# Two of ten score additions to GpSimd in the first attention, and preparation work put in another order

## The edit

In the first attention the score's own 0.2 part becomes the bias of the exponential; VectorE's operation becomes a plain addition of the row of maxima, and for source tiles 4 and 9 of each head GpSimd makes that addition. The gathers leave this block: those of `slot_of` move to the projection and the second attention, and those of `weight` to the second attention and into GpSimd's loop of the relational block, four for each pair of tiles, where GpSimd also no longer copies each index column (VectorE turns all of them to integers at once). The chain for the relations moves from the counts block to the projection. The degree is summed over the 34 relation columns instead of the 1,280 source columns. In the first block the two prefix products come before the transposes of W1, and the score products come between the tiles.

```diff
-                    pe.wait_ge(s_const, 4)
+                    pe.wait_ge(s_tot, 1)
+                    nc.tensor.matmul(PS[:EP, 7, 0:NT], tri[:EP, :EP], tot[:EP, 0:NT], start=True, stop=True)
+                    nc.tensor.matmul(PS[:, 7, 64:64 + NT], ones[:EP, :], tot[:EP, 0:NT],
+                                     start=True, stop=True).then_inc(s_pref, 1)
                     pe.wait_ge(s_w1, 16)
...
-                    pe.wait_ge(s_tot, 1)
-                    nc.tensor.matmul(PS[:EP, 7, 0:NT], tri[:EP, :EP], tot[:EP, 0:NT], start=True, stop=True)
...
+                    pe.wait_ge(s_fold, 1)
                     for j in range(NT):
                         turn(j)
                         place_columns(columns(j))
+                        if j in (4, 8):
+                            scores(j // 4 - 1)
+                    scores(2)
...
-                        link(v.tensor_reduce(deg[:, :], C[:, :, 0:NP], AX.X, ALU.add))
+                        link(v.tensor_reduce(deg[:, :], C[:, :, NP:], AX.X, ALU.add))
...
+        BY_POOL = (4, 9)
...
                 @block.gpsimd
                 def _(pool):
-                    groups = pool.value_load(n_groups[0:1, 0:1], min_val=GROUPS_MIN, max_val=GROUPS)
-                    walk(pool, groups, range(WALKS), slot_table, slot_at, slot_of, s_sld)
-                    walk(pool, groups, range(W_HEADS), inv_count, weight_at, weight, s_wload)
-                    walk_done(pool, groups, s_sld)
+                    with pool.Fori(0, HEADS // 2) as i:
+                        for g in range(2):
+                            h = i * 2 + g
+                            pool.wait_ge(s_rm, h + 1)
+                            for k in BY_POOL:
+                                pool.wait_ge(s_pre, h * NT + (k + 1))
+                                nc.gpsimd.tensor_tensor(tt[:, k % SLOTS, :], tt[:, k % SLOTS, :], rows_m[:, g, :],
+                                                        ALU.add).then_inc(s_subp, 1)
...
-                                act.wait_ge(s_sub, h * NT + (k + 1))
-                                nc.scalar.activation(tt[:, k % SLOTS, :], tt[:, k % SLOTS, :], ACT.Exp).then_inc(s_exp, 1)
+                                if k in BY_POOL:
+                                    act.wait_ge(s_subp, h * NB + (BY_POOL.index(k) + 1))
+                                else:
+                                    act.wait_ge(s_sub, h * len(mine) + (mine.index(k) + 1))
+                                nc.scalar.activation(tt[:, k % SLOTS, :], tt[:, k % SLOTS, :], ACT.Exp,
+                                                     bias=u_neg[:, ds(h, 1), k:k + 1].rearrange("p o k -> p (o k)")).then_inc(s_exp, 1)
...
                             def shift(k):
+                                if k in BY_POOL:
+                                    return
                                 dve.wait_ge(s_pre, h * NT + (k + 1))
-                                v.scalar_tensor_tensor(tt[:, k % SLOTS, :], tt[:, k % SLOTS, :],
-                                                       u_neg[:, ds(h, 1), k:k + 1].rearrange("p o k -> p (o k)"),
-                                                       rows_m[:, g, :], ALU.add, ALU.add).then_inc(s_sub, 1)
+                                v.tensor_tensor(tt[:, k % SLOTS, :], tt[:, k % SLOTS, :], rows_m[:, g, :], ALU.add).then_inc(s_sub, 1)
...
+                    pool.wait_ge(s_slots, 16)
+                    walk(pool, groups, range(S_SECOND), slot_table, slot_at, slot_of, s_sld)
...
                     pe.wait_ge(s_w2e, 2 * KH + 1)
+                    pe.wait_ge(s_runs, 1)
...
-                    walk(pool, groups, range(W_SECOND, WALKS), inv_count, weight_at, weight, s_wload)
-                    walk_done(pool, groups, s_wload)
+                    walk(pool, groups, range(S_SECOND, WALKS), slot_table, slot_at, slot_of, s_sld)
+                    walk(pool, groups, range(W_SECOND), inv_count, weight_at, weight, s_wload)
+                    walk_done(pool, groups, s_sld)
...
+                    for i in range(TL // 2):
+                        with pool.If(tiles > i * 2):
+                            gather(i * 2 + 1)
+                            gather(i * 2 + 2)
+                        if at < DST_TILES:
+                            weights(at)
+                            at += W_PAIRS
+                    walk_done(pool, groups, s_wload)
```

More of the change, by code:

```diff
@@ L41 @@
 WALKS = GROUPS * GT // WALK
-W_HEADS, W_SECOND = 4, 9
+S_SECOND, W_SECOND, W_PAIRS = 5, 2, 4
 DST_TILES = GROUPS * GT
@@ L109, in gnn_kernel @@
         rtab = keep("rtab", [P, REL_ROOM])
+        rtab_i = rtab[:, :].bitcast(i32)
         pair_tile = keep("pair_tile", [P, NT, RELATIONS], bf16)
@@ L157, in all_moved @@
             sp.wait_ge(s_moved, 16 * moves[0])
+        s_sld = [sem(f"slots_gathered{u}") for u in range(2)]
         s_wload = [sem(f"weights_gathered{u}") for u in range(2)]
@@ L399, in move, with score_rows @@
                                        banks(2 * (j % 2), KD * P)).then_inc(s_m0, 1)
+                    def score_rows(n):
+                        at, w = UV[n]
+                        act.wait_ge(s_uvd, n + 1)
+                        nc.scalar.copy(uvT[:, at:at + w], PS[:2 * HEADS, 6 + n % 2, 0:w]).then_inc(s_uvr, 1)
                     act.wait_ge(s_ones, 1)
@@ L423, in _ @@
                         move(j)
-                    for n, (at, w) in enumerate(UV):
-                        act.wait_ge(s_uvd, n + 1)
-                        nc.scalar.copy(uvT[:, at:at + w], PS[:2 * HEADS, 6 + n % 2, 0:w]).then_inc(s_uvr, 1)
+                        if j in (5, 9):
+                            score_rows(j // 4 - 1)
+                    score_rows(2)
                     act.wait_ge(s_uvt, 1)
@@ L567, in _ @@
                         last.then_inc(s_w1t, 1)
-                    pe.wait_ge(s_tot, 1)
-                    nc.tensor.matmul(PS[:EP, 7, 0:NT], tri[:EP, :EP], tot[:EP, 0:NT], start=True, stop=True)
-                    nc.tensor.matmul(PS[:, 7, 64:64 + NT], ones[:EP, :], tot[:EP, 0:NT],
-                                     start=True, stop=True).then_inc(s_pref, 1)
                     place_columns(LEAD[0])
@@ L585, in _, with scores @@
                     place_columns(LEAD[2])
[L586 to L590, removed]
+                    def scores(n):
+                        at, w = UV[n]
                         pe.wait_ge(s_m0, (at + w) // P)
@@ L598, in _ @@
                         last.then_inc(s_uvd, 1)
+                    pe.wait_ge(s_fold, 1)
+                    for j in range(NT):
+                        turn(j)
+                        place_columns(columns(j))
+                        if j in (4, 8):
+                            scores(j // 4 - 1)
+                    scores(2)
+                    place_columns(TAIL[0:8])
                     pe.wait_ge(s_uvr, 3)
@@ L603, in _ @@
                     last.then_inc(s_uvt, 1)
-                    place_columns(TAIL)
+                    place_columns(TAIL[8:])
+        present = holder(counts_life)("present", [P, NT, RELATIONS])
         with ExitStack() as st:
@@ L620, in gnn_kernel @@
                 zero16 = sb2("zero16", [P, NT * RELATIONS], bf16)
[L621 to L632, removed]
                 s_counts = sem("counts_done")
@@ L635, in gnn_kernel @@
                     "zeros_ready", "distances", "dst_hot_ready", "hot_ready", "hot_used", "group_added"))
[L636 to L640, removed]
+                s_inv, s_cT, s_cTe, s_deg = (sem(n) for n in (
+                    "inverse_counts", "ct_turned", "ct_moved", "deg_ready"))
+                s_pc = sem("pairs_counted")
                 with nc.Block() as block:
@@ L644, in _ @@
                     def _(sp):
-                        sp.wait_ge(s_tables, 1)
+                        sp.wait_ge(s_inv, 1)
                         sp.dma_start(inv_count.rearrange("(j p r) o -> p j (r o)", p=P, r=RELATIONS), inv[:, :, :]).then_inc(s_moved, 16)
-                        sp.wait_ge(s_tables, 2)
-                        sp.dma_start(slot_table.rearrange("(j p r) o -> p j (r o)", p=P, r=RELATIONS), pairi[:, 0, :, :]).then_inc(s_moved, 16)
-                        all_moved(sp, 2)
+                        all_moved(sp, 1)
                     @block.scalar
@@ L717, in _ @@
                         v.tensor_scalar(present[:, :, :].rearrange("p j r -> p (j r)"), banks(6, NT * RELATIONS), 0.0, None,
-                                        ALU.is_gt).then_inc(s_pres, 1)
+                                        ALU.is_gt)
                         link(v.tensor_scalar(inv[:, :, :], C[:, :, NP:], 1.0, None, ALU.max))
-                        v.reciprocal(inv[:, :, :], inv[:, :, :]).then_inc(s_tables, 1)
-                        link(v.tensor_reduce(deg[:, :], C[:, :, 0:NP], AX.X, ALU.add))
+                        v.reciprocal(inv[:, :, :], inv[:, :, :]).then_inc(s_inv, 1)
@@ L755, in _ @@
-                        link(last)
```

(126 more changed lines are left out.)

## The computation

```python
# attention layer, for each head
h = (x @ W.T).reshape(n, heads, out_ch)
e = leaky_relu(a_src[src] + a_dst[dst], 0.2)
m = segment_max(e, dst)
ex = exp(e - m[dst])
alpha = ex / (segment_sum(ex, dst)[dst] + EPS)
out = segment_sum(alpha[:, :, None] * h[src], dst) + bias
# relational layer
seg = edge_type * n + dst
mean = segment_sum(x[src], seg) / maximum(segment_sum(ones, seg), 1)
h1 = einsum('rni,rio->no', mean, W_rel) + x @ W_root + b_rgcn
deg = segment_sum(ones, dst) + 1          # graph convolution
norm = rsqrt(deg)[src] * rsqrt(deg)[dst]
```

## Where the time went without the edit

| what | us |
|---|---|
| time, median of 3 runs (2583.80 to 2585.01) | 2584.22 |
| time of the profiled execution | 2581.27 |
| its span in the trace | 2579.5 |
| PE busy | 2297.4 (89%) |
| DVE busy | 1452.0 (56%) |
| ACT busy | 753.5 (29%) |
| POOL busy | 798.2 (31%) |
| DVE busy from 130 to 340 us | 201.22 of 210 |
| DVE busy from 560 to 690 us (first attention) | 128.78 of 130 |

### One profiled run, no edit

One profiled execution on the slowest core, in us unless ns is written; L12 is line 12 of the kernel. 1 busy time (PEld: TensorE's weight loads), 2 busy tenths in 40 slices (PEclk: granted clock), 3 DMA queues, 4 the chain that ended last, 5 costly groups with the idle time before them and its releaser, 6 DMA issues. The chain is left out here.

```text
span 2579.5 us, 46806 instructions
## 1 busy us (share of the span) xinstructions
PE 2297.4 (89%) x14035; PEld 1810.5 (70%) x14080; DVE 1452.0 (56%) x2097; ACT 753.5 (29%) x1007; POOL 798.2 (31%) x823
## 2 busy tenths in 40 slices
PE   5989799488869928969999999999999997999999
PEld 3666544377756615558888888888888885555878
DVE  7899999899954755233544444444444442343322
ACT  3267420477741131121222322322322220000210
POOL 0000058777637350001222222222222225776000
PEclk8999899799988969989999999999999998999999
DMA  3000011122121056243465555555555547887022
GB/s 113 2 1 0 3 44 41 42 62 61 61 86 42 26 199 268 117 171 115 178 219 195 183 212 203 183 203 211 183 194 217 187 146 280 306 291 278 1 66 77
DMA packets 135073, 352.60 MB, mean 137 GB/s; under 512 B 26765, under 2 KB 50290, under 8 KB 134888
## 3 DMA queue, kind: packets, MB, share of 16 engines
q1 hardware_dynamic: 78264, 171.13, 18.7%
q0 software_dynamic: 37168, 127.24, 14.8%
q10 hardware_dynamic: 19584, 53.49, 5.2%
HBM read 257.02 MB, written 94.77 MB: 136 GB/s over the span
## 5 line engine op out<-in xcount | busy, mean ns | idle before, releaser
L1501 PE MATMUL PS<-whi,ghi 128*128 (+1 forms) x1752 | 463.1, 345 | 0.0
L1501 PE MATMUL PS<-whi,glo 128*128 (+1 forms) x1752 | 451.4, 339 | 0.0
L1501 PE MATMUL PS<-wlo,ghi 128*128 (+1 forms) x1752 | 448.7, 337 | 0.0
L1385 ACT CAST ghi<-PS 128x768 fp32r<-128x768 f32 x147 | 117.8, 801 | 744.8 <-issue 351.8
L168 POOL DMA_INDIRECT slot_of<-slot_table,slot_at x176 | 210.5, 1196 | 391.0 <-issue 391.0
L1501 PEld LDWEIGHTS PS<-wlo,ghi 128*128 128x128 f32 x1752 | 268.1, 188 | 39.6
L1501 PEld LDWEIGHTS PS<-whi,glo 128*128 128x128 f32 x1752 | 267.2, 188 | 38.3
L1501 PEld LDWEIGHTS PS<-whi,ghi 128*128 128x128 f32 x1752 | 268.2, 189 | 32.6
L1431 DVE TENSOR_TENSOR glo<-PS,ghi 128x768 fp32r<-128x768 f32 x147 | 140.8, 958 | 247.9 <-ACT ghi L1385 247.9
L1444 DVE COPY region_h<-PS 128x768 f32<-128x768 f32 x136 | 130.0, 956 | 243.8 <-PE PS L1501 243.8
L1007 PE MATMUL PS<-region_h,region_x 128*128 x1600 | 207.5, 290 | 63.8 <-DVE region_x L971 63.8
(11 more groups left out here) (279 smaller groups left out, 3162.7 us busy)
## 6 DMA issues: line engine op xcount, KB each, us to landing
wraw<-in_L_gnn_W_rel_dram SPq DMA_DIRECT2D x34, 2304.0 KB
msg_dram<-region_h ACTq DMA_DIRECT2D x136, 384.0 KB, 2.4
msg_dram<-CT SPq DMA_DIRECT2D x54, 384.0 KB, 3.7
region_h<-uv_rows SPq DMA_DIRECT2D x18, 640.0 KB, 4.5
ct_dram<-CT SPq DMA_DIRECT2D x1, 6400.0 KB
region_h<-ct_dram SPq DMA_DIRECT2D x10, 640.0 KB, 4.8
region_p<-m_rows SPq DMA_DIRECT2D x8, 640.0 KB, 6.9
h_dram<-region_p SPq DMA_DIRECT2D x8, 640.0 KB, 4.3
```

The lines of the kernel that those rows point to most:

```text
L1501: last = nc.tensor.matmul(banks(2 + 2 * u, DIM)[:, a:a + w], g[:, u, k, :], w_[:, slot, k, a:a + w].rearrange("p o n -> p (o n)"), start=( ...
```

## A guess before measuring

The prediction read each gain at the end of its barrier-ended stage, with VectorE pacing the first attention. It summed 10 + 16 + 8 - 3 = 31 us, so 2553 us, range 2538 to 2571.

## Measured

The kernel needs nearly the same time, 0.38% less.

With the change the kernel takes 2575.39 us (median of 6 runs, 2572.97 to 2578.37), against 2584.68 us for the kernel before, measured beside it: a ratio of 0.9962, with a 95% interval of 0.9950 to 0.9975. That is 9 us faster, about a third of the forecast gain. The profiled execution's span is 2573.1 us.

The account below looks back on a forecast made before the run.

Parts of the forecast that it names:

- Prefix products first: Preparation stage: issued before the transposes of W1, they let the one-hot columns start about 11 us sooner; 10 us gained.
- score products moved between the tiles: Preparation stage: the move only reorders TensorE's work; nothing gained or lost.
- Shorter degree sum and the table arithmetic moved: Counts stage: summing 340 columns instead of 12,800 ends ScalarE's copies sooner, and table arithmetic leaves the stage; 16 us gained.
- Two of ten additions leave VectorE: First attention, where VectorE sets the pace: at most 25 us gained; a third kept, 8 us, as tile 9 has little cover.
- The rival that GpSimd and VectorE slow each other in reading SBUF: First attention: 16 adds cost 80 us against 48 us of gains, time about 2616 us; slower had chance 0.05.
- The projection, 3 us lost: Second projection: the moved work fits mostly under the wait for W2; 3 us charged for TensorE's new wait.
- Gathers later, no cost: Gathers leave the first attention's loop for later stages, where GpSimd seems to have room; zero.

## Looking back

### Why the prediction was wrong

The forecast was 2553 us, 31 us of gain, within 2538 to 2571; measured were 2575.39 us, 9 us of gain. The main cause: the loop of the first attention lost 19.3 us where it was to gain 8, because VectorE stands still while GpSimd adds. With the ten additions back on VectorE and all else of the change kept, the kernel took 2555.07 us, 26.6 us less than the kernel before the change beside it (2581.68 us), and the loop took 273.06 instead of 295.28 us.

- *Prefix products first, 10 us; score products moved between the tiles, nothing.* The first held: VectorE's wait of 11.09 us became 0.23, and TensorE began the transposes of the first node tile 9.8 us sooner (at 60.98 instead of 70.80 us). The stage gained 12.9 us, and some 2 of the other 3.1 are the score products' new place, which was not worth nothing: while TensorE makes them VectorE's one-hot columns get ahead, and the 16 products of the next tiles take 2.98 us instead of 3.46, at a granted clock of 1.00 (2.4 GHz) in both kernels. That is read from the two traces; no run isolates it.
- *Shorter degree sum and the table arithmetic moved, 16 us.* Held, and low: the block became 19.5 us shorter. The sum fell from 13.43 to 0.45 us, and ScalarE's copies now end the block, without the 4.2 us of table arithmetic behind them; these two make 17 us, as the forecast's own times do (339.5 less 322.5). The copies and TensorE's transposes that feed them took 12.9 instead of 14.5 us, at a mean granted clock of 1.00 instead of 0.84.
- *Two of ten additions leave VectorE, 8 us of a possible 25.* This step failed, in its sign. It took the time saved on VectorE for a gain from which only the wait for GpSimd's sum at the head's last tile could take something, and put VectorE's own loss at nothing. What the runs show: GpSimd's addition of 2.89 us stops VectorE's concurrent addition or product for about 2.7 us. Sixteen of them cost 43 us and take 16 x 1.40 = 22 us off VectorE, a loss of 21 us; the measured difference with and without them is 22.2 us. The wait for the sum that the forecast worried about cost little, 0.16 us at the tile looked at, since VectorE was held up until about the same moment; in the whole loop VectorE is idle for 2.5 us more than with the additions back on it.
- *The rival that GpSimd and VectorE slow each other in reading SBUF* was the forecast's strongest way to a slower kernel. It named what happened, but it stayed out of the sum, slower as a whole had a chance of 0.05, and the price was 80 us, 3 us of stretch and 2 us of stall for each addition. Measured are 2.7 us of standstill for each, and next to no stall on top. When GpSimd added a scratch tile that nobody waits for, the loop still grew by 31.5 us, so it is the addition itself and not the wait for its sum. That the kernel came out faster all the same is owed to the two early stages.
- *The projection, 3 us lost.* Too small: 7.9 us. The block's last store is issued 169.1 instead of 166.6 us after the block's start, 2.5 us later, which is near the forecast: TensorE's new wait and the small products before it take 3.3 us where there were 0.3. The other 5.4 us is the time from that store to the next block, 7.1 instead of 1.7 us, in which the block waits for GpSimd's gathers.
- *Gathers later, no cost.* True for the second attention and the relational block (-0.2 and -0.8 us), not for the projection, as just said. When 16 gathers were moved from the projection to the second attention, the first became 4.5 us shorter and the second 5.9 us longer, and the time stayed the same, 2554.79 us against 2555.07. The projection still took 173.00 us then, 4.7 more than before the change: the new wait remained, and the products ahead of it took 18.65 us instead of 16.53, at a mean granted clock of 0.55 instead of 0.63.

The Trainium skill, "GPSIMD Engine Reference", section "Elementwise — side-by-side cycle accounting", gives 4497 ns for GpSimd's addition of 2,048 float32 elements per partition; by proportion that is an estimate of 2.81 us for 1,280, and the trace has 2.89. The forecast had allowed two to three VectorE additions for it, 3.1 to 4.6 us, which was not too little. What was missing is that VectorE pays for it too.

### What to carry to other kernels

Before an elementwise operation moves to GpSimd, look at what VectorE does meanwhile: where VectorE is busy without gaps on instructions that read two tiles of SBUF, the move may not add an engine: for the 128x1280 additions of this kernel it exchanged 1.4 us of VectorE for 2.7 us of standstill. An untouched instruction whose mean grows (here 1.48 to 1.76 us) is the sign to look for in the trace. And work that is moved "off the path" has to be followed to the end of the block that takes it up: once GpSimd's gathers had one block less to run in, 80 of them held up the end of the projection.

### What was not expected of the hardware

- VectorE's standstill is nearly as long as GpSimd's instruction: 2.69 us for 2.89, and 2.11 us for 2.32.
- It goes both ways. In the kernel whose GpSimd sums nobody needs, the addition that begins at 583.94 us takes 6.38 us instead of 2.32: VectorE had begun a product 0.08 us before, then ran an addition in 1.48 us without a gap, and only the last two products of the head, begun at 586.67 us, took 2.1 us more than undisturbed. GpSimd's addition ends at 590.32 us, so if it worked for its usual 2.32 us it began at 588.0, when the first of these two products was done and the second waited for its exponential (until 588.2 us). The same length, 6.37 to 6.38 us, is recorded at tile 9 of all eight heads. The Trainium skill, "SBUF — State Buffer", section "Summary: rules for kernel authors", says that the second engine blocks until the first one's operation finishes; here, by these times, GpSimd waited behind three VectorE instructions in a row, and the measurement decides. That a gap of VectorE lets it in is read from the times alone; no run varied the gap.
- An addition of one tile to itself took GpSimd 2.32 us, one of two tiles 2.89 us, for the same 1,280 elements.
